# Last stage by pairs of batches with a turned shared layer, and the expert tile's step reordered

## The edit

- Last stage: the unit is a pair of batches. One load of x1 and one store of the result move 256 rows. ACT makes the normed rows by one activation per batch with scale and bias, and x1 plus the normed rows by another with the scale one larger, which DVE made by an addition before. The gate and up products keep the weights in PE and stream the turned rows of the pair, so that their result is already turned; the transpose of the inner rows and its copy go. DVE's and ACT's steps on the inner rows and the final addition take a pair at once.
- Gathers: POOL takes the row numbers from `out_row` itself, without a copy; their buffers are eight deep in place of four.
- Expert tiles: PE's step is transpose of the inner rows (three tiles behind), down product (four behind), transposes of the new tile, gate and up product (one behind). The experts of eight tiles come in two reads of one word, at two places of the turn.
- The gate and norm arithmetic on all batches, done on DVE ahead of the tiles before, is spread over DVE's steps 2 to 7 of the tiles.

```diff
     TURNS = TILES // TURN + 1
     assert E & (E - 1) == 0, "an expert's digit has whole bits"
-    DIGITS = (TURN + 2) // 2
+    LAG = 4
+    DIGITS = (TURN + LAG) // 2
     DIGIT_BITS = (E - 1).bit_length()
     FILLS = 4
...
         xe, xe_t = carved(v_room, 0, 4), carved(v_room, 4 * D, 2, (P, DC, P))
         te, ge, he, he_t = (carved(v_room, 6 * D + 2 * n * I, 2, (P, I)) for n in range(4))
-        tsh, gsh, hsh, hsh_t = (carved(v_room, 10 * D + 2 * n * I, 2, (P, I)) for n in range(4))
+        tsh, gsh, hsh_t = (carved(v_room, 10 * D + 4 * n * I, 2, (P, 2 * I)) for n in range(3))
 
         out_row = sb("out_row", [P, BATCHES * TOP_K], u32)
-        gather_row = [sb(f"gather_row{n}", [P, TOP_K], u32) for n in range(4)]
-
-        first, second = carved(q_room[0], 0, 4), carved(q_room[0], 4 * D, 4)
-        x1_back, both = carved(q_room[1], 0, 4), carved(q_room[1], 4 * D, 4)
-        centred, xn3 = carved(k_room[0], 0, 2), carved(k_room[0], 2 * D, 2)
-        xn3_t = carved(k_room[0], 4 * D, 2, (P, DC, P))
-        total = carved(k_room[0], 6 * D, 2)
-        part, part2 = carved(k_room[1], 0, 2), carved(k_room[1], 2 * D, 2)
+
+        pair = (P, 2, D)
+        first, second = carved(q_room[0], 0, 8), carved(q_room[1], 0, 8)
+        xn3, total = carved(k_room[0], 0, 2, pair), carved(k_room[0], 4 * D, 2, pair)
+        part = carved(k_room[1], 0, 2, pair)
+        x1_back = [half for room in c_t for half in carved(room[:].rearrange("p c t -> p (c t)"), 0, 2, pair)]
+        xn3_t = [room[:, :, 0:2 * P] for room in xn_t]
+        both = x_res
         ye = carved(k_room[1], 4 * D, 2)
 
...
         pe_h = [b4[:, 0:P], b5[:, 0:P]]
         pe_y = [b6[:, 0:D], b7[:, 0:D]]
+        pe_xn3 = [ps_s[:, n, :].rearrange("p (c t) -> p c t", c=DC) for n in range(2)]
+        pe_gsh = [ps_s[:, 2 + n, :] for n in range(2)]
+        pe_sh = [b6[:, :], b7[:, :]]
 
         wk_in, wq_in, wv_in, w_in, w_in2 = (sem(n) for n in ("wk_in", "wq_in", "wv_in", "w_in", "w_in2"))
...
 
             def last_step(i):
+                o = i.before(4)
+                if o.exists():
+                    after(sp, S["total_done"], o)
+                    sp.dma_start(pair_rows(out, o), total[o.slot]).then_inc(total_out[o.slot], 16)
                 if i.exists():
                     after(sp, S["both_done"], i.before(4))
-                    sp.dma_start(x1_back[i.slot4][:], rows(x1_dram, i)).then_inc(x1_in[i.slot4], 16)
-                o = i.before(5)
-                if o.exists():
-                    after(sp, S["total_done"], o)
-                    sp.dma_start(rows(out, o), total[o.slot][:]).then_inc(total_out[o.slot], 16)
-
-            for_all_steps(BATCHES, 5, last_step, 4)
+                    sp.dma_start(x1_back[i.slot4], pair_rows(x1_dram, i)).then_inc(x1_in[i.slot4], 16)
+
+            for_all_steps(PAIRS, 4, last_step, 4)
             for n in range(2):
-                sp.wait_ge(total_out[n], BATCHES // 2 * 16)
+                sp.wait_ge(total_out[n], PAIRS // 2 * 16)
 
...
                 pool.wait_ge(ye_out[n], TILES // 2 * 16)
 
-            def rows_for_gather(b):
-                landed(pool, first_in, b.before(4))
-                landed(pool, second_in, b.before(4))
-                g.tensor_copy(gather_row[b.slot4][:], out_row[:, bass.ds(b.number * TOP_K, TOP_K)]
-                              ).then_inc(S["gather_row_done"], 1)
-
-            rows_for_gather(Batch(0, 0, BATCHES, 4))
-
             def last_step(i):
 
-
-                n = i.before(-1)
-                after(pool, S["gather_row_done"], i)
-                after(pool, S["part2_done"], i.before(4))
-                if n.exists():
-                    rows_for_gather(n)
+                after(pool, S["part2_done"], pair_of(i.before(8)))
                 for k, (dst, signal) in enumerate(((first, first_in), (second, second_in))):
-                    g.indirect_dma_start(dst[i.slot4][:], None, ys_dram[:, :], bass.IndirectOffsetOnAxis(
-                        ap=gather_row[i.slot4][:, k:k + 1], axis=0)).then_inc(signal[i.slot4], 16)
-
-            for_all_steps(BATCHES, 0, last_step, 4)
+                    column = i.number * TOP_K + k
+                    g.indirect_dma_start(dst[i.slot8], None, ys_dram[:, :], bass.IndirectOffsetOnAxis(
+                        ap=out_row[:, column:column + 1], axis=0)).then_inc(signal[i.slot8], 16)
+
+            for n in range(BATCHES):
+                last_step(Batch(0, n, BATCHES, 8))
 
 
...
 
             def last_step(i):
-                t, h = i.before(1), i.before(3)
+                t = i.before(1)
                 if i.exists():
                     landed(act, x1_in, i)
-                    after(act, S["xn3_done"], i.before(2))
-                    a.activation(centred[i.slot][:], x1_back[i.slot4][:], ACT.Identity, bias=of_batch(i, 2)
-                                 ).then_inc(S["centred_done"], 1)
-                if h.exists():
-                    after(act, S["hsh_turned"], h)
-                    after(act, S["shared_made"], h.before(2))
-                    copy(hsh_t[h.slot][:], pe_h[h.slot]).then_inc(S["hsh_kept"], 1)
-                if i.exists():
-                    after(act, S["centred_done"], i)
                     after(act, S["xn3_turned"], i.before(2))
-                    after(act, S["both_done"], i.before(2))
-                    a.activation(xn3[i.slot][:], centred[i.slot][:], ACT.Copy, scale=of_batch(i, 3)
-                                 ).then_inc(S["xn3_done"], 1)
+                    for j in range(2):
+                        b = of_pair(i, j)
+                        m = a.activation(xn3[i.slot][:, j, :], x1_back[i.slot4][:, j, :], ACT.Identity,
+                                         bias=of_batch(b, 2), scale=of_batch(b, 3))
+                    m.then_inc(S["xn3_done"], 1)
+                    after(act, S["part_done"], i.before(4))
+                    for j in range(2):
+                        b = of_pair(i, j)
+                        m = a.activation(both[b.slot8][:], x1_back[i.slot4][:, j, :], ACT.Identity,
+                                         bias=of_batch(b, 2), scale=of_batch(b, 4))
+                    m.then_inc(S["both_done"], 1)
                 if t.exists():
                     after(act, S["gsh_made"], t)
                     after(act, S["gsh_done"], t.before(2))
-                    a.activation(tsh[t.slot][:], pe_gu[t.slot][:, 0:I], ACT.Tanh, scale=0.5
+                    a.activation(tsh[t.slot][:], pe_gsh[t.slot][:, 0:2 * P], ACT.Tanh, scale=0.5
                                  ).then_inc(S["tsh_done"], 1)
                 if i.exists():
                     after(act, S["xn3_turned"], i)
                     after(act, S["gsh_made"], i.before(2))
-                    copy(xn3_t[i.slot][:], pe_xe[i.slot]).then_inc(S["xn3_kept"], 1)
-
-            for_all_steps(BATCHES, 3, last_step, 4)
+                    copy(xn3_t[i.slot], pe_xn3[i.slot]).then_inc(S["xn3_kept"], 1)
+
+            for_all_steps(PAIRS, 1, last_step, 4)
 
 
...
-            v.reciprocal(gate_sum[:], gate_sum[:]).then_inc(S["gate_done"], 1)
-            dve.wait_ge(S["gate_done"], 4)
-            v.tensor_tensor(gate_all, gate_all, gate_sum[:].unsqueeze(2).to_broadcast([P, BATCHES, TOP_K]),
-                            ALU.mult).then_inc(S["gate_done"], 1)
-            dve.wait_ge(S["gate_done"], 5)
+            def finish_kept(n):
+
+                if n == 2:
+                    dve.wait_ge(S["norm_kept"], BATCHES)
+                    v.scalar_tensor_tensor(kept[:, :, 2], kept[:, :, 2], -1.0, kept[:, :, 3], ALU.mult, ALU.mult)
+                    v.tensor_scalar_add(kept[:, :, 4], kept[:, :, 3], 1.0).then_inc(S["norm_ready"], 1)
+                if n == 3:
+                    dve.wait_ge(S["gate_exp"], BATCHES)
+                    dve.wait_ge(S["norm_ready"], 1)
+                    v.tensor_scalar_add(gate_all, gate_all, 1.0).then_inc(S["gate_done"], 1)
+                if n == 4:
+                    dve.wait_ge(S["gate_done"], 1)
+                    v.reciprocal(gate_all, gate_all).then_inc(S["gate_done"], 1)
+                if n == 5:
+                    dve.wait_ge(S["gate_done"], 2)
+                    v.tensor_tensor(gate_sum[:], gate_all[:, :, 0], gate_all[:, :, 1], ALU.add).then_inc(S["gate_done"], 1)
+                if n == 6:
+                    dve.wait_ge(S["gate_done"], 3)
+                    v.reciprocal(gate_sum[:], gate_sum[:]).then_inc(S["gate_done"], 1)
+                if n == 7:
+                    dve.wait_ge(S["gate_done"], 4)
+                    v.tensor_tensor(gate_all, gate_all, gate_sum[:].unsqueeze(2).to_broadcast([P, BATCHES, TOP_K]),
+                                    ALU.mult).then_inc(S["gate_done"], 1)
 
             def tile_step(i):
...
 
             for_all_steps(TILES, 3, tile_step, 4)
 
             def last_step(i):
-                b, t, d = i.before(1), i.before(2), i.before(4)
-
```

(153 more changed lines are left out.)

## The computation

```python
def _mlp(x, wg, wu, wd):
    return jnp.einsum('bsi,id->bsd', jax.nn.silu(x @ wg) * (x @ wu), wd)
router_logits = jax.nn.sigmoid(x @ gate_w + gate_b)
expert_values, expert_indices = jax.lax.top_k(router_logits, k=TOP_K)
expert_values = expert_values / jnp.sum(expert_values, axis=-1, keepdims=True)
...
expert_weighted = jnp.sum(expert_values[..., None] * selected, axis=2)
return x + _mlp(x, shared_wg, shared_wu, shared_wd) + expert_weighted   # x: the normed input
...
x = x + _L0_xattn_ref(_layernorm(x, axis=-1), ctx_1024, ctx_1024, ...)
x = x + _L0_ffn_ref(_layernorm(x, axis=-1), ...)
```

## Where the time went without the edit

| | us |
|---|---|
| time, median of 3 (lowest, highest) | 1947.54 (1946.4, 1948.23) |
| the profiled execution, and its span | 1946.58, 1944.7 |
| first gate and up product of the expert tiles, start | 1117.50 |
| last down products of the expert tiles, start | 1595.60 |
| first gather of the last stage, start | 1600.37 |
| busy in 1400 to 1500: PE, DVE, ACT, POOL | 97.32, 64.23, 37.67, 0.00 |
| busy in 1700 to 1800: PE, DVE, ACT, POOL | 78.63, 76.61, 62.17, 82.35 |
| granted clock of PE in both stretches, of full speed | 1.00, 0.98 |

### One profiled run, no edit

One profiled execution on the slowest core, in us unless ns is written; L12 is line 12 of the kernel. 1 busy time (PEld: TensorE's weight loads), 2 busy tenths in 40 slices (PEclk: granted clock), 3 DMA queues, 4 the chain that ended last, 5 costly groups with the idle time before them and its releaser, 6 DMA issues.

```text
span 1944.7 us, 59892 instructions
## 1 busy us (share of the span) xinstructions
PE 1797.0 (92%) x17573; PEld 1279.3 (66%) x17573; DVE 1549.1 (80%) x6269; ACT 1031.5 (53%) x2593; POOL 918.8 (47%) x1507
## 2 busy tenths in 40 slices
PE   5999999999999999999999599999999988787776
PEld 3666666666666666666666477777777765454454
DVE  4899999999999999999998766666666657777777
ACT  2566666666666666666665233333333336566664
POOL 2355555555555555555554493000000008888887
PEclk8999999999999999999999799999999999999999
DMA  6766666666666666666665544444444446676666
GB/s 188 197 193 183 192 179 192 179 184 192 183 180 191 186 187 185 181 190 182 191 170 172 162 143 151 153 151 150 152 152 150 151 141 192 195 203 200 199 200 179
DMA packets 255198, 345.16 MB, mean 177 GB/s; under 512 B 36388, under 2 KB 222117, under 8 KB 246693
## 3 DMA queue, kind: packets, MB, share of 16 engines
q1 hardware_dynamic: 191140, 238.53, 42.4%
q0 software_dynamic: 24576, 67.14, 12.4%
q10 hardware_dynamic: 39168, 35.67, 5.3%
HBM read 194.40 MB, written 146.80 MB: 175 GB/s over the span
## 4 chain that ended last, share of the span: by engine, by line
PE 51%; issue 20%; POOL 17%; DMA 9%; DVE 2%; POOLq 0%; SPq 0%; ACT 0%; DVEq 0%; ACTq 0%
PE b L1036 24%; PE ps_s L1036 17%; DMA q_room<-expert_out,gather_row 6%; POOL q_room L561 6%; POOL expert_in L485 4%; PE ps_s L1205 3%; POOL mv L472 3%; POOL x_res L510 2%; PE b L1217 2%; PE b L1114 2%; POOL spare_pool L467 1%; PE b L1078 1%; DMA expert_out<-k_room 1%; POOL gather_row L547 1%; PE b L1100 1%
## 5 line engine op out<-in xcount | busy, mean ns | idle before, releaser
L472 POOL TENSOR_TENSOR mv<-ve,minus_half 128x1 f32<-128x1 f32 x256 | 142.7, 557 | 411.9 <-DVE ve L730 411.3
L760 DVE TENSOR_REDUCE neg_max<-ps_s 128x8 f32<-128x1024 f32 x256 | 300.3, 1216 | 5.3 <-PE ps_s L1036 5.3
L1036 PE MATMUL ps_s<-eg_sb,v_room 128*128 x1088 | 284.3, 384 | 1.9 <-DVE v_room L982 0.7
L583 ACT ACTIVATE probs<-ps_s 128x1024 f32<-128x1024 f32 x256 | 248.2, 1021 | 71.1 <-PE ps_s L1036 71.1
L485 POOL DMA_INDIRECT expert_in<-xn,slot_int x256 | 258.9, 1011 | 45.4 <-issue 45.3
L561 POOL DMA_INDIRECT q_room<-expert_out,gather_row x256 | 251.2, 981 | 59.3 <-issue 51.3
L547 POOL COPY gather_row<-out_row 128x2 uint32<-128x2 uint32 x128 | 29.3, 229 | 415.0 <-DMA expert_out<-k_room 414.4
L1036 PEld LDWEIGHTS ps_s<-eg_sb,v_room 128*128 128x128 f32 x1088 | 185.9, 191 | 24.6 <-issue 10.4
L571 ACT ACTIVATE v_room<-ps_s 128x256 f32<-128x256 f32 x272 | 104.5, 384 | 175.5 <-PE ps_s L1205 160.9
L975 DVE COPY v_room<-b 128x128 f32<-128x128 f32 x272 | 79.2, 291 | 137.2 <-PE b L1217 135.8
L1036 PE MATMUL b<-ed_sb,v_room 128*128 x544 | 163.7, 383 | 0.1
(11 more groups left out here) (166 smaller groups left out, 4136.0 us busy)
## 6 DMA issues: line engine op xcount, KB each, us to landing
v_room<-expert_in SPq DMA_DIRECT2D x272, 128.0 KB, 2.1
expert_out<-k_room ACTq DMA_DIRECT2D x272, 128.0 KB, 1.9
k_room<-halves SPq DMA_DIRECT2D x128, 256.0 KB, 4.0
q_room<-halves SPq DMA_DIRECT2D x128, 256.0 KB, 3.8
halves<-qk_hi SPq DMA_DIRECT2D x192, 128.0 KB, 2.1
x_sb<-in_x SPq DMA_DIRECT2D x128, 128.0 KB, 3.1
c_t<-in_ctx_t SPq DMA_DIRECT2D x32, 512.0 KB, 4.3
halves<-qk_lo SPq DMA_DIRECT2D x128, 128.0 KB, 2.1
```

Source lines behind the costliest of these rows:

```text
L472: g.tensor_tensor(target[b.slot][:, 2:3], source[b.slot][:], minus_half[:], ALU.pow).then_inc(done, 1)
L583: a.activation(probs[s.slot][:, pair:pair + 2, :, :], ps_s[:, pair:pair + 2, :].rearrange("p r (c t) -> p r c t", c=HC), ACT.Exp, scale=DH ...
L760: v.tensor_reduce(neg_max[s.slot][:, pair:pair + 2, :], ps_s[:, pair:pair + 2, :].rearrange("p r (c t) -> p r c t", c=HC), axis=AX.X, op=A ...
L1036: return t.matmul(dst, left, right, start=first, stop=last, skip_group_check=shared)
```

## On the chip

The kernel now needs 1.8% less time.

The changed kernel takes 1912.7 us (median of 4, 1912.18 to 1915.29) against 1947.88 us of the kernel before in the same comparison: a ratio of 0.9819, 95% interval 0.9802 to 0.9836, or 35 us less. The profiled execution took 1913.16 us, with a span of 1911.1 us.

A forecast was written before the change was run, and what follows sets the result against it. The prediction took PE's stream to bound the expert tiles and POOL's indirect gathers the last stage: 1947.5 - 23 (tiles) - 7 (last stage) = 1917 us, range 1900 to 1938.

The forecast's parts named there:

- A read of registers costs 0.82 us at every eighth tile: Expert tiles: each of 34 reads leaves PE idle about 0.82 us, 28 us in all; about 23 us should go.
- what was counted as a risk: Expert tiles: each of the two reads for eight tiles stays exposed at 0.82 us, 28 us more; no separate chance given.
- The reads are hidden because they stand behind the gate and up product: Expert tiles: PE's sequencer works ahead while four long matmuls are queued; part of the expected 23 us gain.
- Every wait of the products behind a read is a step older: Expert tiles: the new order makes these waits a step older, letting PE's sequencer work ahead; part of the 23 us.
- POOL sets the pace of the last stage: Last stage: without the row-number copy a gather takes 0.97 + 0.30 us, 2.54 a batch against 2.60.
- The gain of the last stage: Last stage: 8 us or a little more from POOL over 128 batches, counted as 7 because the x1 loop comes close.
- POOL's pace before: Last stage of the kernel before: 77 gathers in 100 us, read as 2.60 us for a batch of two.
- The load loop of x1: Last stage: store, x1 load and following steps need 5.2 us a pair against POOL's 5.08; at 5.7, 18 us more.
- The gate arithmetic spread over the first tiles: First expert tiles: moving the gate arithmetic there was expected to gain under 1 us.
- The two stages: The expert tiles, about 476 us, and the last stage, about 347 us, follow each other and are both changed.
- The sum of 1917 us: Whole kernel: 1947.5 us less 23 for the expert tiles and 7 for the last stage.

## Looking back

### Why the prediction was right in size, and wrong in some of its reasons

The main cause of the 35 us is in the expert tiles: their stretch became 22.4 us shorter in the traces, and the new step of the tiles alone, on the kernel before, brought 23.3 us. PE no longer runs out of work while its sequencer reads the experts' numbers into registers. Before, a read of two words took the sequencer 1.11 us (median from 1200 to 1560 us) and PE had 0.53 us of work left when it began; in the changed kernel a read of one word takes 0.59 us and PE has 0.79 us left. The rest, 12.6 us, is POOL's issuing of gathers in the last stage.

- A read of registers costs 0.82 us at every eighth tile, and 23 of 28 us go: the size was right. The steps of 2.45 us at every eighth tile are gone in the changed kernel, and the stretch lost 22.4 us. That 23 and 22.4 lie so close is in part luck, since about half of the gain came from what was counted as a risk, the two short reads.
- The reads are hidden because they stand behind the gate and up product, with more work queued ahead of them: right, but for about half of the gain. With both words in one read at the new place, the tiles took 473.5 us in place of 482.9 (with two short reads 460.5 in place of 472.6), and the work left at a read's start was 0.88 us in place of 0.53, against a read of 1.11 us. That read still shows, and the whole kernel was 14 us slower than the change.
- Every wait of the products behind a read is a step older: this step failed. The new order with lags of three and four tiles is the old sequence of PE's products, begun at another point, and the inner rows that PE transposes were ready 0.29 us before PE loaded them in both kernels; for the operands of the down and of the gate and up product it is 1.03 and 0.94 us, also in both. So PE still waited for DVE there, 5.4 us between 1200 and 1560 us (3.8 before). Where the wait for the inner rows really was a step older, with PE's old order kept under lags of three and four tiles, the rows were ready 1.92 us ahead and PE never waited for DVE. That took the tiles from 482.9 to 464.3 us with one read and to 455.2 with two, and with two reads the kernel was faster than the changed one, 1906.8 against 1912.7 us (ratio to before 0.9779, interval to 0.9796, against 0.9819, interval from 0.9802), although its reads stand behind the shorter down product.
- That there are two reads was counted as a risk; it is a gain. The split alone made the kernel before 9.5 us faster, its reads falling from 1.11 to 0.59 us each, and taking it out of the changed kernel cost 14 us. In the tiles the split is worth 10.3 us at the old place of the read and 13.0 at the new one.
- Why a read is exposed before, the trace shows. DVE had a tile's inner rows ready only 0.30 us before PE loaded them:

```profile
1400.43 0.29 DVE L982 SCALAR_TENSOR_TENSOR v_room<-v_room,ps_s 128x128 f32<-128x128 f32 x1
...
1401.02 0.14 PEld L1217 LDWEIGHTS b<-ident,v_room 128*128 128x128 f32 x1
```

  All 25 reads between 1200 and 1560 us began 0.28 us after such rows were ready, with one transpose and one down product passed on in between, so the sequencer had been held by that wait. That fits what the Trainium skill states (Perfetto Trace Analysis, section Sequencer Loop): the sequencer takes one instruction after the other, pushes engine instructions into a queue, and executes control instructions itself. The trace agrees: while the sequencer read for 1.11 us, PE worked off the 0.53 us that were passed on and then sat idle, 26.9 us of "issue" before and 3.6 after. How much work can be queued at most is not shown.
- POOL sets the pace of the last stage, and without the copy a gather with its gap takes 1.27 us: right, it is 1.28 us from first to last gather. The copy alone explains the stage: taken out of the kernel before, with single batches and four buffers kept, it brought the gathers from 338.4 to 325.1 us, and the changed kernel has 325.8. So the pairs, the turned shared layer, the deeper buffers and ACT's and DVE's saved work brought nothing more to the time; they lie in the slack of engines that wait for the gathers.
- The gain of the last stage was mis-sized at 7 us; the gathers alone became 12.6 us shorter, and 1.1 us went to a longer end. The term that missed is POOL's pace before. It was read as 2.60 us a batch from a count of 77 gathers in 100 us, but from first to last gather it is 2.65, and after the change 2.56 in place of the 2.54 forecast, so that the gathers gained 12.6 us and not 8. The load loop of x1, estimated at 5.2 us a pair and so above POOL's 5.08, didn't bind: from the store's issue to ACT's use of x1 the median is 4.45 us, not 4.9 (and 3.54 before, where one case of 4.26 had been read), and POOL's wait for DVE was 0.6 of 100 us. Nor does the 7 follow from that loop, since 5.2 us a pair is the 2.60 a batch that was read for before, and would have left no gain at all.
- The gate arithmetic spread over the first tiles was taken for under 1 us; no gain from it shows. The new tile step without it took 458.3 us for the tiles, the whole change 460.5.
- The two stages were put at about 476 and 347 us; in the trace they are 483 us, to the first gather, and 344 us. The sum of 1917 us does not hang on them.

### What to carry to other kernels

Where an engine's sequencer reads registers in the middle of a pipelined loop, compare how long a read takes with how much work the engine has left when it begins. Three things helped here: a read behind a longer product (9 to 12 us), two short reads in place of one long (9 to 13 us), and a wait for something that was done a whole step earlier (17 to 19 us, not part of this change). Reordering a step and raising its lags together can leave the sequence as it was, so measure from a result's end to its use before a wait is called older. And where POOL's issuing of indirect DMAs sets the pace, take every other instruction off POOL first; work saved on the engines that wait for the gathers bought nothing here.

### What was not expected

- The gap ahead of a gather is 0.30 us when the instruction before it is a gather and 0.15 to 0.16 us when it is the small copy. So a copy of about 0.2 us cost far less than its length at the place itself (1.32 to 1.35 us from start to start with it in the rows around 1750 us, 1.25 to 1.28 without). A wait of POOL for a buffer's last reader fits into the same 0.30 us.
- A gather whose row numbers came from the copied tile took 968 ns in the median, one that read them in the large table 946 ns. The means, which add up to the time, differ less: 981 ns against 973 in the changed kernel and 970 with the copy alone taken out, 2 to 3 us for 256 gathers. Why they are shorter is not shown.
- The transfer runs on after POOL is free: a gather keeps POOL for 0.95 us and lands 3.3 us (median) after its issue. The Trainium skill says so too (Perfetto Trace Analysis, section DMA Instruction — SWDGE (GPSIMD)): the end that the profile shows is that of the descriptors, not of the data.
- What delays DVE's inner rows in the tiles of the changed kernel shows at its longest wait: DVE first stood 1.63 us for a store to `expert_out` that had not yet freed its buffer, and PE then waited for DVE. Whether deeper buffers there would gain was not tried.

```profile
1450.79 0.42 DVE L1001 COPY k_room<-b 128x256 f32<-128x256 f32 x1 [1.63 <-DMA expert_out<-k_room]
...
1451.98 0.14 PEld L1223 LDWEIGHTS b<-ident,v_room 128*128 128x128 f32 x1 [0.93 <-DVE v_room L996]
```
